# Splitting each weight half on GpSimd in eight slices of 512 columns instead of one of 4096

### Which function is being tuned?

```python
x = x + gcn(layernorm(x))          # relu(A_norm @ (xn @ W) + b), 1250 nodes, 1024 features, 40000 edges
x = x + lstm_step(layernorm(x))    # three gates: xn @ W.T + b, sigmoid and tanh
x = x + sage2(layernorm(x))        # twice: h @ W_self + (A_mean @ h) @ W_neigh + b
x = x + moe(layernorm(x))          # out += weights[:, e] * (xn @ expert_w[e] + expert_b[e]), 8 experts
```

### Which lines change?

Each split becomes a loop over the 8 blocks of 512 columns. The cast of block k is issued ahead of the subtraction of block k-1, so that casts and subtractions alternate. `w_ready` still comes at the end of the half. The second weight half of the first stage was made in two parts of 2048 columns, with `part_ready` after the first; now it is made in the same eight slices, with `part_ready` after the fourth.

```diff
@@ def split(n, i)
-                nc.gpsimd.tensor_copy(w_hi[i][:], w_raw[i][:]).then_inc(w_hi_made, 1)
-                pool.wait_ge(w_hi_made, n + 1)
-                nc.gpsimd.tensor_tensor(out=w_lo[i][:], in0=w_raw[i][:], in1=w_hi[i][:].bitcast(F32),
-                                        op=ALU.subtract).then_inc(w_ready, 1)
+                for k in range(KC + 1):
+                    if k < KC:
+                        nc.gpsimd.tensor_copy(w_hi[i][:, k], w_raw[i][:, k]).then_inc(w_hi_made, 1)
+                    if k:
+
+                        pool.wait_ge(w_hi_made, n * KC + k)
+                        last = nc.gpsimd.tensor_tensor(out=w_lo[i][:, k - 1], in0=w_raw[i][:, k - 1],
+                                                       in1=w_hi[i][:, k - 1].bitcast(F32), op=ALU.subtract)
+                last.then_inc(w_ready, 1)
@@ the second half of the first stage
-            first, rest = slice(0, KC // 2), slice(KC // 2, KC)
-            nc.gpsimd.tensor_copy(w_hi[1][:, first], w_raw[1][:, first]).then_inc(part_hi_made, 1)
-            pool.wait_ge(part_hi_made, 1)
-            nc.gpsimd.tensor_tensor(out=w_lo[1][:, first], in0=w_raw[1][:, first], in1=w_hi[1][:, first].bitcast(F32),
-                                    op=ALU.subtract).then_inc(part_ready, 1)
-            nc.gpsimd.tensor_copy(w_hi[1][:, rest], w_raw[1][:, rest]).then_inc(w_hi_made, 1)
-            pool.wait_ge(w_hi_made, 2)
-            nc.gpsimd.tensor_tensor(out=w_lo[1][:, rest], in0=w_raw[1][:, rest], in1=w_hi[1][:, rest].bitcast(F32),
-                                    op=ALU.subtract).then_inc(w_ready, 1)
+            for k in range(KC + 1):
+                if k < KC:
+                    nc.gpsimd.tensor_copy(w_hi[1][:, k], w_raw[1][:, k]).then_inc(w_hi_made, 1)
+                if k:
+                    pool.wait_ge(w_hi_made, KC + k)
+                    last = nc.gpsimd.tensor_tensor(out=w_lo[1][:, k - 1], in0=w_raw[1][:, k - 1],
+                                                   in1=w_hi[1][:, k - 1].bitcast(F32), op=ALU.subtract)
+                if k == KC // 2:
+                    last.then_inc(part_ready, 1)
+            last.then_inc(w_ready, 1)
```

More of the change, by code:

```diff
@@ L237, in build @@
         w_hi_made = sem("w_hi_made")
-        part_hi_made = sem("part_hi_made")
         part_ready = sem("part_ready")
```

### What does the profiler show before the change?

One profiled execution on the slowest core, in us unless ns is written; L12 is line 12 of the kernel. 1 busy time (PEld: TensorE's weight loads), 2 busy tenths in 40 slices (PEclk: granted clock), 3 DMA queues, 4 the chain that ended last, 5 costly groups with the idle time before them and its releaser, 6 DMA issues.

```text
span 2525.3 us, 24642 instructions
## 1 busy us (share of the span) xinstructions
PE 2274.4 (90%) x9830; PEld 1779.0 (70%) x9830; DVE 824.6 (33%) x1575; ACT 492.2 (19%) x829; POOL 439.2 (17%) x105
## 2 busy tenths in 40 slices
PE   1899775998994899989999998999999999999998
PEld 0577564776773777767877776866777777777777
DVE  6998535443343611122221215712111111111111
ACT  2896442310111221122221222200000000000000
POOL 4000102222220220210212200231222232222220
PEclk9999897999997899999999998998999999999999
DMA  3001322113112221212322223100001100000002
GB/s 92 27 33 69 97 91 102 61 53 99 42 58 92 87 80 50 76 48 96 112 74 82 69 67 127 43 34 0 34 33 45 55 33 33 33 33 33 33 33 81
DMA packets 52931, 154.27 MB, mean 61 GB/s; under 512 B 3340, under 2 KB 3797, under 8 KB 52713
## 3 DMA queue, kind: packets, MB, share of 16 engines
q1 hardware_dynamic: 36998, 90.09, 10.9%
q0 software_dynamic: 15840, 62.92, 7.2%
HBM read 124.27 MB, written 28.73 MB: 61 GB/s over the span
## 4 chain that ended last, share of the span: by engine, by line
PE 68%; DMA 18%; DVE 8%; ACT 2%; issue 2%; SPq 1%; DVEq 0%; ACTq 0%
PE ps L1053 58%; DMA x_d<-xo 7%; DMA a<-counts_d 5%; PE ps L1134 3%; PE ps L1136 2%; ACT a_hi L570 2%; PE ps L1064 2%; DMA xin<-x_d 2%; DVE hot_k L723 1%; PE ps L1249 1%; DVE counts L732 1%; DVE xo L934 1%; DMA bias<-lstm_b 1%; DVE xin L830 1%; PE ps L1166 1%
## 5 line engine op out<-in xcount | busy, mean ns | idle before, releaser
L1053 PE MATMUL ps<-w_hi,xt_hi 128*125 128x512 f32 x2560 | 1033.6, 404 | 49.5 <-DVE xt_lo L876 26.8
L1053 PE MATMUL ps<-w_lo,xt_hi 128*125 128x512 f32 x2560 | 1017.4, 397 | 0.0
L1053 PE MATMUL ps<-w_hi,xt_lo 128*125 128x512 f32 x2560 | 1015.7, 397 | 0.0
L1053 PEld LDWEIGHTS ps<-w_hi,xt_hi 128*125 128x125 f32 x2560 | 480.3, 188 | 174.5 <-issue 46.1
L1053 PEld LDWEIGHTS ps<-w_hi,xt_lo 128*125 128x125 f32 x2560 | 479.2, 187 | 121.7
L1053 PEld LDWEIGHTS ps<-w_lo,xt_hi 128*125 128x125 f32 x2560 | 479.8, 187 | 112.3
L996 DVE SCALAR_TENSOR_TENSOR acc<-ps,lg,acc 125x512 f32<-125x512 f32 x160 | 120.1, 751 | 743.4 <-PE ps L1053 742.8
L461 POOL TENSOR_TENSOR w_lo<-w_raw,w_hi 128x4096 fp32r<-128x4096 f32 x31 | 280.5, 9049 | 11.1 <-issue 8.5
L1134 PE MATMUL ps<-z_hi,a_hi 125*125 125x512 f32 x400 | 166.2, 415 | 37.1 <-ACT a_hi L570 35.4
L459 POOL CAST w_hi<-w_raw 128x4096 fp32r<-128x4096 f32 x31 | 111.9, 3609 | 313.7 <-DMA w_raw<-expert_w 137.5
L570 ACT ACTIVATE a_hi<-a 125x1250 fp32r<-125x1250 uint16 x40 | 102.6, 2565 | 326.7 <-DMA a<-counts_d 326.7
(11 more groups left out here) (138 smaller groups left out, 1425.8 us busy)
## 6 DMA issues: line engine op xcount, KB each, us to landing
w_raw<-expert_w POOLq DMA_DIRECT2D x16, 2048.0 KB, 8.6
x_d<-xo SPq DMA_DIRECT2D x60, 250.0 KB
w_raw<-lstm_w POOLq DMA_DIRECT2D x6, 2048.0 KB, 11.2
a<-counts_d SPq DMA_DIRECT2D x40, 305.2 KB
xo<-x_d SPq DMA_DIRECT2D x40, 250.0 KB
xin<-x_d SPq DMA_DIRECT2D x18, 500.0 KB
w_raw<-sage_wn POOLq DMA_DIRECT2D x4, 2048.0 KB, 10.6
w_raw<-sage_ws POOLq DMA_DIRECT2D x4, 2048.0 KB, 11.6
```

The source lines that it names most:

```text
L1053: last = mm(dst[0:P, :], xt[:, t, k, :], w[i][:, k, :], start=k == 0 and n == 0, stop=k == KC - 1 and n == 2)
```

### How long did it take before?

| what | value |
|---|---|
| time, median of 3 (lowest to highest) | 2540.47 us (2538.39 to 2544.73) |
| span of the profiled execution | 2525.3 us |
| busy share: TensorE matmul / VectorE / ScalarE / GpSimd | 90% / 33% / 19% / 17% |
| GpSimd casts of 4096 columns: count, mean | 31, 3609 ns |
| GpSimd subtractions of 4096 columns: count, mean | 31, 9049 ns |
| GpSimd cast / subtraction of 2048 columns | 1.88 us / 4.52 us |
| VectorE, two one-hot operations (L723) at 62.19 us | 0.47 us |
| VectorE normalization (L830) at 442.40 us | 0.81 us |
| VectorE sum into `xo` (L934, L864), short case | 0.69 us |
| VectorE busy in 37 to 62 us / 62 to 110 us / 110 to 220 us | 25.0 of 25 / 45.95 of 48 / 102.83 of 110 us |
| TensorE matmul busy in 37 to 62 us | 3.72 of 25 us |

### What was predicted before the run?

TensorE was taken to bound most of the span, with long GpSimd operations holding VectorE up on the chain. The terms 48 - 6 - 10 + 8 + 2 = 42 us less gave 2498 us, range 2480 to 2520.

### Did it help?

Change in run time: -2.6%.

The kernel with the change took 2471.11 us (median of 4, 2470.87 to 2473.85), against 2539.43 us (2536.69 to 2544.73) of the kernel before in the same comparison: a ratio of 0.9738, 95% interval 0.9708 to 0.9767, or 68 us less. It is faster by more than was forecast: 68 us against 42 us, outside the range.

A forecast was written before the change was run, and what follows sets the result against it.

The forecast's parts named there:

- GpSimd's own extra time: Splits on GpSimd: off the path, finishing some 35 us early; eight casts cost about 1.1 us more, subtractions scale almost exactly.
- The late holds: LSTM, normalization and first SAGE passes: VectorE operations of 0.69 or 0.81 us take 8.2 to 9.4 us; forecast 30 us gained.
- the short waits: On the same chain: 10 us of the gain come back as several waits of up to 1.15 us each.
- the excess of five long operations: Five of the six held VectorE operations on the last-ending chain: 40 us of the 48 us excess.
- smaller stalls: Cast-long stalls of 3 to 4 us ahead of the long ones, and in the aggregation passes: about 8 us gained.
- TensorE would regain part of it: LSTM passes: about 6 us of the excess worth nothing, since TensorE idled 13 us there for 16 us of excess.
- The first stage: VectorE full, both halves split: GpSimd's total hold stays near 25 us, so only 2 us gained.
- The long operation in the aggregation of the first stage: One of the six held VectorE operations on the chain, counted in full at 8 us within the 48 us excess.
- The smaller holds behind the first SAGE pass: SAGE stages and experts after that pass: some 2 us, part of the 8 us counted for smaller stalls.

### Why the prediction had the mechanism right and the size wrong

**The main cause.** A GpSimd instruction that reads and writes SBUF holds up VectorE operations of certain kinds until it ends, so a subtraction of 4096 columns (9.05 us) turned VectorE operations of 0.7 or 0.8 us into ones of 8 to 9.4 us on the chain that sets the end. Slices of 512 columns (1.29 us median) leave at most about 1.1 us of waiting. The length of one instruction is the lever: with two slices of 2048 columns the longest of these operations took 4.1 to 5.0 us and the kernel was 34 us faster, with eight 68 us; eight casts followed by eight subtractions gave 69 us, so the alternation adds nothing that shows. This part of the forecast, that VectorE waits for a slice instead of a half and that GpSimd's own extra time is off the path, was right. That extra time itself was under-sized: a subtraction of 512 columns was put at 1.15 us, and the forecast's figures give some 35 us for the whole kernel, where GpSimd was busy for 77 us more; no stretch shows that it cost anything.

**Which operations wait.** In the trace they are the one-hot `tensor_scalar` from bfloat16 in SBUF, `tensor_scalar` in float32 (the normalization), and operations with two operands in SBUF. A sum with one operand in PSUM took its usual 0.40 us under a subtraction, and the statistics of normalization their usual 0.68 us. The Trainium skill (SBUF — State Buffer, section "Who interferes with whom") states the rule behind it: a VectorE instruction with two SBUF inputs, or in a two-port mode, contends with GpSimd for one shared pair of ports, which is held for the whole instruction. The trace agrees in that a held one-hot operation and the subtraction beside it both took 4.52 us; no row shows in which mode the one-hot operation ran.

**The steps that failed.** The forecast was 42 us less, and the medians are 68 us apart. The rows that the forecast added up came from an execution with a span of 2525.3 us. Against that one the kernel after (span 2469.3 us) is 56 us shorter, and the other 12 us are what that execution was shorter than the median. The points below, up to the one on the smaller holds, divide the 56 us by that same profile.

- *The late holds were under-priced, by 12 us: the lower clock behind a hold had no term, and the short waits had too large a one.* The forecast had the excess of five long operations (40 us) and, among its smaller stalls, some 6 us of two operations held ahead of them (3.6 and 3.9 us long). It took off 6 us because TensorE would regain part of it in the LSTM passes, and 10 us for several short waits in place of one long one: 30 us. In the four stretches in which these are paid for (the normalization with the first LSTM pass, a later LSTM pass, the last LSTM rows with the next normalization, and the first SAGE pass) 8.8 + 16.0 + 9.4 + 8.0 = 42 us went. Of these, 35.4 us are less idle time of TensorE, and 6.9 us are shorter busy time of the same number of matmuls. So 11 us were lost between the excess and the idle time, where the forecast took off 16 us, and the clock gave 7 us for which there was no term. The 6 us that TensorE regains were right: in the later LSTM pass there were 19.4 us of excess and 13.0 us less of idle time. That leaves at most some 5 us for the short waits in place of 10 us. With slices each of them is 0.1 to 1.1 us, and TensorE is idle for 0.3 us in the later LSTM pass and for 2.0 and 2.7 us in the first LSTM and the first SAGE pass. What part of the 5 us is theirs is not shown.
- *The clock, in rows.* In the later LSTM pass the granted clock was 0.93 of 2.4 GHz before and 1.00 with slices, and 242 matmuls were busy for 59.1 and 56.1 us; with only two LSTM halves in slices they were busy for 56.2 us and the kernel was 13.5 us faster. In the first LSTM pass and the first SAGE pass the clock went from 0.92 to 1.00, and 258 matmuls from 55 us to 53 us. The timeline of TensorE before shows it: after 9.8 us of idle time behind the held sum, matmuls took 0.63 us (the level of 1.2 GHz) until 623.4 us, where at 2.4 GHz they take 0.40 us. After 3.2 us of idle time the clock stayed up.

```profile
607.89 0.40 PE L1053 MATMUL ps<-w_hi,xt_lo 128*125 128x512 f32 x1
618.08 0.79 PE L1053 MATMUL ps<-w_hi,xt_hi 128*125 128x512 f32 x1 [9.79 <-DVE tmp L901]
618.66 0.63 PE L1053 MATMUL ps<-w_lo,xt_hi 128*125 128x512 f32 x1
...
635.21 0.50 PE L1053 MATMUL ps<-w_hi,xt_hi 128*125 128x512 f32 x1 [3.17 <-DVE cell L901]
635.54 0.40 PE L1053 MATMUL ps<-w_lo,xt_hi 128*125 128x512 f32 x1
```

- *The first stage was put at 2 us, and it was worth 7 us to its end* (with it alone in slices the whole kernel took 2526.07 us against 2535.84 us). The reasoning was that GpSimd's total hold stays the same. It even grew, from 25 to 28 us. But a held VectorE operation gets in at the end of each GpSimd instruction, and there were 32 of these instead of 6. From 37 us to the end of the holds VectorE ran 10 one-hot operations before and 30 after, and with them, once the ones ahead had got through, 4 and 19 operations that do not contend; TensorE's busy time went from 3.7 to 9.8 us.
- *The long operation in the aggregation of the first stage was counted in full, at 8 us, and was worth next to nothing.* After its 8.3 us the kernel before caught up: the next sums into `xo` started 3.0 us after its end and then 9.2, 4.6 and 5.9 us apart, while with slices they come about 7 us apart, each a store of 6.3 to 6.9 us followed by a load into the same buffer. With whole halves the stretch took 165.9 us in the profile that the forecast read and 169.3 to 169.8 us in three others, with eight slices 167.8 to 168.7 us in three.
- *The smaller holds behind the first SAGE pass were put at some 2 us and gave 9.4 us*: 7.3 us in the SAGE stages, where the longest last 2 to 4 us, and 2.1 us in the experts, with one hold of 7.5 us.
- *The profile was taken for the median.* The span was 2525.3 us and the median 2540 us, and 1.7 us is all that a time has over its span. That is 12 of the 26 us by which the forecast fell short. A second profile of the same kernel has a span of 2535.7 us, 10 us more: 3.9 us in the aggregation, which slices do not shorten, and 3.2 and 3.5 us in the late and in the smaller holds.

**What the sum would have been.** By the profile that the forecast read: 7.2 (first stage) - 2.8 (aggregation) + 42.2 (the four stretches with long operations) + 9.4 (the rest) = 56 us, against 2 + 8 + 30 + 2 = 42 us as forecast. By the typical one: 7.0 + 1.1 + 45.4 + 12.9 = 66 us.

**Where a hold is paid.** Behind the first LSTM pass two stretches took as long before as with slices (112.7 and 56.5 us), though VectorE was held in them too: TensorE is busy for 112.1 of 112.7 and 56.2 of 56.5 us. The operations on `cell` that were held there, 2.5 to 6.5 us long, cost nothing and are rightly not in the sum. The held sum of 9.4 us there is paid one pass later: each later sum into `xo` waits for stores and loads of its buffer, so the eighth began 73.6 us after the start of that pass's weight load, against 57.8 us with slices (59.1 us with only two halves in slices), and met the next split. Two rows on `cell` from the timeline of before:

```profile
491.49 2.55 DVE L927 TENSOR_TENSOR cell<-cell,tmp 125x512 f32<-125x512 f32 x1 [0.76 <-ACT tmp L609]
...
497.07 6.46 DVE L927 TENSOR_TENSOR cell<-cell,tmp 125x512 f32<-125x512 f32 x1 [0.76 <-ACT tmp L609]
```

What stays open is how the run-to-run spread of before (2524 to 2546 us over all its executions) divides among single holds; two profiles show the places where it arises and no more. That the spread comes from the holds is supported by the kernels with all halves in eight slices, where 4 executions of each lie within 3 us, but the kernel with only the later halves in slices took 2485.9 us in one of its four executions, some 10 us over the others. Whether the whole halves of its first stage or something else did that is not shown.

### What carries over to other kernels?

An engine that is idle four fifths of the time can still set the pace through the length of one instruction: look in the timeline for operations of VectorE that last ten times their usual and end with a GpSimd one. Cut the GpSimd instruction to about the length of what it holds up (512 columns was the finest tried here); the fixed cost of eight instructions instead of one was paid by an engine that waited 28 us or more for a free arena ahead of all weight loads but the first. When such holds are priced, look for each at whether TensorE goes idle behind it, in the same pass or the next, add the matmuls that run at the lower clock after a long idle stretch, count the small holds too, and read them from a profile whose time is near the median.

### What did the runs show of the hardware that was not expected?

- One GpSimd subtraction, the first after the kernel's only `partition_all_reduce`, starts 6.9 to 9.7 us late in each of the eight profiles, with nothing to wait for in the records, while the casts between them start at once. From the timeline of the second profile of before:

```profile
242.84 0.38 POOL L493 PARTITION_ALL_REDUCE dmax_all<-dmax  x1 [179.83 <-DVE dmax L786]
...
263.96 3.60 POOL L459 CAST w_hi<-w_raw 128x4096 fp32r<-128x4096 f32 x1 [13.86 <-DMA w_raw<-lstm_w]
275.04 8.99 POOL L461 TENSOR_TENSOR w_lo<-w_raw,w_hi 128x4096 fp32r<-128x4096 f32 x1 [7.47 <-issue]
```

  The Trainium skill (GPSIMD Engine Reference, section "Instruction dispatch") says that the first call to freshly loaded code pays an instruction-memory load of approximately 6 us with no visible instruction in the profile. The size is near it; no run here shows that this is the cause. The delay is in every kernel, 8.5 us in the first profile of before and 9.6 us after, so it is not what the change took away.
- A contending VectorE operation gets in between two GpSimd instructions even when they are issued back to back: with eight subtractions in a row in 11.4 us the longest VectorE operation was 1.61 us.
- The wait goes both ways: with slices the median of the subtractions is 1.29 us, and each of the ten that its timeline shows singly with 1.7 to 1.8 us began up to 0.5 us after a VectorE operation with two operands in SBUF, or a normalization, and before that one's end.
- The kernel with long holds is also less regular: 2524 to 2546 us over 41 executions before, 2471 to 2474 us over four after.
